# Zeroing two count tables: the spare cells sent first, as one row each, and the large zero transfers back to back

## The diff under test

Both spare-cell transfers move ahead of all large zero transfers. Their form changes too: before, 128 partitions each sent one two-byte cell; after, partition 0 sends one row of 128 cells (256 bytes). The 32 large transfers then follow each other with nothing between the two tables. The number of transfers that each table waits for (17) stays the same.

```diff
--- before.py
+++ after.py
@@ -257,10 +257,11 @@
                 sp.wait_ge(zeros_set, 1)
                 for part, done in zip(counts, zeroed):
+                    sp.dma_start(part[NP * NP:NP * NP + P, :].rearrange("(p f) o -> p (f o)", p=1), zeros[0:1, 0:P]).then_inc(done, 16)
+                for part, done in zip(counts, zeroed):
                     v = part[0:NP * NP, :].rearrange("(p j f) o -> j p (f o)", p=P, f=ZF)
                     for j in range(ZEROS):
                         sp.dma_start(v[j], zeros[:]).then_inc(done, 16)
-                    sp.dma_start(part[NP * NP:NP * NP + P, :], zeros[:, 0:1]).then_inc(done, 16)
```

## The program it belongs to

```python
edge_index = jnp.stack([src, dst])
x = _layernorm(x + _L0_gnn_ref(x, edge_index, ...))       # 3 attention layers
x = _layernorm(x + _L1_gnn_ref(x, src, dst, ...))         # sum over neighbours, MLP
x = _layernorm(x + _L2_gnn_ref(x, ..., src, dst))         # dot-product attention
x = _layernorm(x + _L3_gnn_ref(x, edge_index, edge_attr_32, ...))  # edge features, MLP
# in each layer, over the edges:
out = jax.ops.segment_sum(msg, dst, num_segments=N)
```

## Where the time went without the edit

| | |
|---|---|
| time, median of 3 runs | 5892.55 us (5889.69 to 5895.9) |
| profiled execution, its own time | 5916.56 us |
| its span in the trace | 5914.7 us |
| POOL busy over the span | 3880.3 us, 66% |
| PE, DVE, ACT busy over the span | 60%, 53%, 44% |
| adds to the count tables (POOL, L330) | 806, 1254.3 us busy, 1556 ns each, 389.3 us idle before them |
| large zero transfers (SP, L262) | 32 of 1250.0 KB, median 32.7 us from issue to landing |
| spare-cell transfers (SP, L263) | 2 of 0.2 KB, median 42.6 us from issue to landing |

### One profiled run, no edit

How to read it: one execution, slowest core, us unless ns; L and a number is a source line. 1 busy time by engine, 2 the same in 40 slices (tenths; PEclk the granted TensorE clock), 3 DMA queues, 4 the chain that set the end, 5 groups by cost and what they waited for, 6 DMA issues and landing times. The chain is left out here.

```text
span 5914.7 us, 68105 instructions
## 1 busy us (share of the span) xinstructions
PE 3519.7 (60%) x25247; PEld 2223.5 (38%) x25248; DVE 3123.2 (53%) x3383; ACT 2631.4 (44%) x4143; POOL 3880.3 (66%) x3309
## 2 busy tenths in 40 slices
PE   3211111221034699987999879997958782576764
PEld 2211111111034455554555445554533330454542
DVE  3544555554379555535555355555569993333323
ACT  1000000000023688887888778885059892222211
POOL 1888888888883667756776567774020687777772
PEclk7555555555566899998999989998979996777766
DMA  8222222222289789847997479975642342332222
GB/s 294 19 18 19 19 19 8 1 1 0 9 274 348 170 187 189 168 86 160 191 196 153 78 167 197 190 156 126 213 164 79 107 129 72 110 81 74 76 53 24
DMA packets 427191, 683.75 MB, mean 116 GB/s; under 512 B 177678, under 2 KB 272397, under 8 KB 422768
## 3 DMA queue, kind: packets, MB, share of 16 engines
q0 software_dynamic: 236096, 287.22, 32.3%
q1 hardware_dynamic: 172432, 350.48, 17.7%
q10 hardware_dynamic: 18336, 41.70, 2.0%
HBM read 540.73 MB, written 138.43 MB: 115 GB/s over the span
## 5 line engine op out<-in xcount | busy, mean ns | idle before, releaser
L330 POOL DMA_INDIRECT counts<-plcell_add,plcell_slot x806 | 1254.3, 1556 | 389.3 <-issue 223.9
L1675 POOL DMA_INDIRECT emxg<-xtab,emsrc x856 | 945.0, 1104 | 452.8 <-issue 259.7
L714 ACT ACT_TABLE_LOAD x1 | 1.3, 1283 | 1617.8 <-PE mtps L702 1617.8
L377 PE MATMUL plpsR<-plpiece,plbefore 128*128 128x500 bf16 (+1 forms) x81 | 47.1, 581 | 822.2 <-DVE plranked L507 809.0
L422 DVE TENSOR_REDUCE plnlow<-plsame 128x13 f32<-128x1664 bf16 x62 | 117.1, 1888 | 671.6 <-DMA counts<-plcell_add,plcell_slot 671.5
L1759 PE MATMUL dotbanks<-emmsg,emsame 128*128 128x96 f32 x1712 | 311.4, 340 | 242.8 <-DVE emsame L1939 235.3
L1161 ACT ACTIVATE ga0prob<-ga0psE,ga0src_fifth 128x512 f32<-128x512 f32 (+1 forms) x700 | 407.8, 680 | 82.3 <-PE ga0psE L1252 79.7
L1161 ACT ACTIVATE ga2prob<-ga2psE,ga2src_fifth 128x512 f32<-128x512 f32 (+1 forms) x700 | 408.3, 683 | 80.0 <-PE ga2psE L1252 77.0
L1161 ACT ACTIVATE ga1prob<-ga1psE,ga1src_fifth 128x512 f32<-128x512 f32 (+1 forms) x700 | 407.4, 678 | 77.9 <-PE ga1psE L1252 75.2
L1252 PE MATMUL ga0psE<-ident,ga0logit 128*128 128x128 f32 x2500 | 393.4, 288 | 60.1 <-DMA ga0logit<-log_counts 38.0
L1252 PE MATMUL ga2psE<-ident,ga2logit 128*128 128x128 f32 x2500 | 395.4, 289 | 56.6 <-DMA ga2logit<-log_counts 32.8
(11 more groups left out here) (403 smaller groups left out, 8598.2 us busy)
## 6 DMA issues: line engine op xcount, KB each, us to landing
ga0logit<-log_counts POOLq DMA_DIRECT2D x88, 512.0 KB
ga1logit<-log_counts POOLq DMA_DIRECT2D x88, 512.0 KB
ga2logit<-log_counts POOLq DMA_DIRECT2D x88, 512.0 KB
counts<-plzeros SPq DMA_DIRECT2D x32, 1250.0 KB, 32.7
mthalf<-counts SPq DMA_DIRECT2D x50, 800.0 KB
log_counts<-mtlogs SPq DMA_DIRECT2D x25, 1600.0 KB
ginhalf<-counts SPq DMA_DIRECT2D x50, 800.0 KB
dotlogs<-log_counts ACTq DMA_DIRECT2D x25, 1600.0 KB
```

The lines of the kernel that those rows point to most:

```text
L330: nc.gpsimd.indirect_dma_start(counts[w][:, :], bass.IndirectOffsetOnAxis(ap=cell_slot[:, g % 2, j:j + 1], axis=0), cell_add[:, g % 2, j:j ...
L377: nc.tensor.matmul(psR[:, f // RANK_BANK, 0:k * BINS], before[:], piece[:, n % 2, f:f + k, :].rearrange("p t b -> p (t b)"), start=True, s ...
L714: nc.scalar.activation(logs[:, n % OUTS, q, :], ps[:, u % 3, 0:BW], ACT.Ln, bias=tiny[:, 0:1], scale=math.e).then_inc(log_made, 1)
L1675: nc.gpsimd.indirect_dma_start(xg[:, h, t, :], None, xtab[:, :], bass.IndirectOffsetOnAxis(ap=src[:, g, t:t + 1], axis=0)).then_inc(gather ...
```

## Expected

The first stage was taken as bound by POOL's chain of adds, at full pace only once table 1 is zeroed. The seventh add starting 25.7 us earlier was to bring the kernel to 5867 us, between 5860 and 5876.

## On the chip

The edit hardly moved the run time (-0.35%).

| | before | after |
|---|---|---|
| time, median of 7 runs each | 5896.57 us (5889.69 to 5909.18) | 5877.88 us (5865.98 to 5881.6) |
| profiled execution, its own time | 5916.56 us | 5880.22 us |
| span of its trace | 5914.7 us | 5878.5 us |

The ratio of after to before is 0.9965, with a 95% interval of 0.9954 to 0.9976. Of 5896.57 us that is 20.6 us less (14.2 to 27.1 us); the two medians differ by 18.7 us. The kernel is faster by about a third of a per cent.

What follows compares the result with a forecast made beforehand.

Steps and rivals of the forecast that it cites:

- the first stage is bound by the chain of adds: First stage: POOL issues an add about every 1.88 us from the seventh on; an earlier seventh add ends the stage equally earlier.
- each spare-cell transfer costs a gap of its own: Behind each table's zeros: table 0's land at 62.2 us, first add at 77.62; table 1's data stop at 128, add at 138.69.
- table 1 would be zeroed at 111.1 us: Zero stream: table 1 follows table 0 at once, 62.2 + 48.9 us; the seventh add starts about 113 instead of 138.69 us.
- 2 us for the two single rows: Head of the zero queue: an estimated 2 us added for the two single rows, putting the seventh add at about 113 us.
- the first six adds, as slow as before, would be through by 109 us: First six adds: crawl behind the zero stream as before, between 63 and 109 us, without holding up the seventh.
- The strongest way to the other side: Queue head: single rows stay tiny writes, both gaps move there, adds start as late or 2 us later; 5895 us; within 0.2% 0.07.
- The total: Whole kernel: 5867 us, 0.43% faster, between 5860 and 5876; chance of faster by over 0.2% 0.91.

## Review

### Why the prediction was right, and where it was off

The kernel became faster by the mechanism that was forecast, and by somewhat less than forecast: 20.6 us by the ratio of the timed runs (14.2 to 27.1 us) against 25.7 us. Part of the nearness of the first stage's start is luck, as shown below.

The main cause is the form of the spare-cell transfer. In the kernel before, 128 partitions each wrote one two-byte cell next to the others, 256 bytes in all. Behind table 0 the adds waited for that until 77.62 us, though the large transfers had landed at about 62.2 us, and from 64 to 76 us the DMA engines moved 28 to 73 GB/s instead of 419, so that table 1's transfers nearly stood still as well; behind table 1 the adds waited again, until 138.69 us. Two more rows of the gap behind table 0 (the last two columns are the DMA share and GB/s):

```profile
68.00:72.00 4.00, 0.00 (x0) 0.00 (x0) 3.75 (x7) 0.00 (x0) 0.00 (x0) 0.53 0.70 42
72.00:76.00 4.00, 0.00 (x0) 0.00 (x0) 3.90 (x12) 0.00 (x0) 0.00 (x0) 0.50 0.98 73
```

With one row of 256 bytes both gaps are gone, and the seventh of 806 adds, the first to table 1, starts at 114.13 us. With the form changed alone it started at 113.03 us and the kernel took 5872.52 us, against 5896.44 us for the kernel before beside it.

- **That the first stage is bound by the chain of adds, so that whatever the seventh add gains the stage gains**: right. The seventh add gained 24.6 us and the last one 24.0 us; in a second pair of traces 22.6 and 25.8 us, where the last add alone differs by 3.6 to 5.4 us between two traces of one kernel.
- **That each spare-cell transfer costs a gap of its own**: right, and the prediction left open which half of the change takes it away. It is the form. With one row in the old place, behind each table, the seventh add started at 113.03 us and the kernel took 0.9955 of the time before (0.9939 to 0.9970). With the order changed alone, still 128 writes, the gap moved to the head of the queue, where the two tables' columns landed 16.8 and 17.0 us after their issue and made one gap of some 12 us together; the seventh add started at 125.68 us and the ratio was 0.9977 (0.9967 to 0.9987). So the new order by itself gives some of the gain, and beside the new form nothing that was seen.
- **What in the form costs**: neither the two bytes nor the 128 rows, but small writes side by side. The same 128 two-byte writes set 512 bytes apart landed in 29.0 us instead of 41.5 to 43.8 us, like 128 writes of 512 bytes (28.8 us), and left no gap. Set 8 bytes apart they left about 2 us. Sixteen of them side by side left no gap to be seen (29.8 us). A second column of 128 in the next 256 bytes made the first add only 2.9 us later and the seventh 6.4 us. This fits writes that queue at one small stretch of memory while another stretch is served beside it, at an estimated 14.6 us / 128 = 0.11 us each; the queue is argued and not shown, since no trace has a row for it, and how large a stretch is stays open. The Trainium skill, "DMA: Bandwidth & Descriptors", section "Specifications", says that below 512 bytes a DMA engine does a read-modify-write. No trace here shows that step itself. The runs add that being small alone was not the cost: two-byte writes 512 bytes apart landed as fast as writes of 512 bytes (29.0 and 28.8 us).
- **That table 1 would be zeroed at 111.1 us and, with 2 us for the two single rows, release the seventh add at 113 us**: the start was forecast well (114.13 us), the reason not. The last zero data moved between 110 and 111 us, close to the forecast. The 2 us had no row behind them, and no run shows them: with no spare cells zeroed at all, the seventh add started only 0.23 us earlier than in the kernel after. The seventh add no longer waited for the zeros but followed the sixth. That the forecast came so near is in part luck: without these 2 us it would have been 111 us, 3 us early.
- **The step that failed: that the first six adds, as slow as before, would be through by 109 us and not hold up the seventh**. They started 9.9 us apart ((112.27 - 62.99) / 5) instead of 9.2, so the sixth started at 112.27 us, about 3 us later than forecast, and the seventh right behind it. Of these 3 us about 1 us shows in the gain, as the difference between 25.7 and 24.6 us. Why the adds were slower is open: while it lasted, the stream moved some 415 to 420 GB/s beside them before and after, and with the order changed alone, where it ran unbroken too, they started 9.4 us apart.
- **The strongest way to the other side, single rows that still go out as many tiny writes at the head of the queue**: it did not happen. It is what the old column did at the head of the queue, and with the two rows there no such gap is seen: the first add started at 62.99 us, and at 62.63 us with no spare cells zeroed at all.
- **The total**: the forecast was 5867 us, and the measured 5877.88 us lies 1.9 us above the upper end of the range that was given. In the same comparison the kernel before was measured at 5896.57 us, 4.0 us above the 5892.55 us from which the gain was subtracted; the ratio applied to 5892.55 us gives 5871.9 us. What is left between the 24.0 us that the first stage gained and the 20.6 us of the ratio lies within the ratio's interval. From the last add to the end of the span the four traces of the two kernels took between 4242.7 and 4269.8 us, with no order between the kernels, so the runs cannot tell whether anything was given back behind the stage.

### What to carry to other kernels

Where a small transfer writes a column of a few bytes from each of 128 partitions to neighbouring addresses, compare when it lands with when the large transfers ahead of it land: here 256 bytes landed some 14.6 us later and nearly stopped the transfers behind them. Send such data as one row from one partition, or drop it where nobody reads it. Moving the columns elsewhere in the queue moves the gap: both at the head still cost some 12 us, though once and not twice. When a gate is opened earlier, look for what is next behind it: here it was the chain of six adds under the stream, which started the seventh at 114.13 us, some 3 us after the last zero data had moved. Zero transfers of a quarter of the size, tried together with twelve adds instead of six on table 0, made the last add 8.5 us later.

### What the runs showed of the hardware that was not expected

- Two columns of 128 neighbouring two-byte writes, sent one right after the other to two different places at the head of the queue, cost one gap of 12 us and not two.
- Late in the gap behind table 1 the DMA engines show no work at all (0 GB/s at a share of 0.00 from 128 us on, and from 130 us on in the second trace), though the transfer landed only at 96.9 + 41.5 = 138.4 us. In the gap behind table 0 they show a share of 0.96 with only 28 GB/s moved. So a share of zero does not tell that a transfer is done, and a high one not that many bytes move.
- With rows of 2500 bytes the zero stream moved about 380 GB/s, with rows of 10000 bytes 420, at a DMA share of about 1.0 both times.
- An add to a table in DRAM lands in 3.0 us at the median; under the zero stream of 420 GB/s the adds to one table started 9 to 11 us apart.
- The mean granted clock of PE between 26 and 50 us differed from run to run for the same matrix work: 1.00 of full speed (2.4 GHz) in both traces of the kernel before, 0.86 and 0.93 in those of the kernel after, and 0.80 in the run with 16 writes; a value between is a mean over parts at 2.4 and parts at 1.2 GHz. In the runs at 0.86 and 0.80 it was DVE that released the first add, at 62.99 and 65.93 us, after the zeros had landed. The seventh add still started at 114.13 and 114.66 us, against 114.22 us in the run at 0.93, so that mark did not show it.
